# Output projection and norm of three sixteen-head stages, moved into the exponent pass and contracted over padded head rows

## The diff under test

For the stages without `mix`:

- The rows of the output weights are laid out 32 a head, with 16 of zeros, on the host. The projection reads AT in place and contracts over four groups of 128 rows. The DMAs into ATc, and ATc itself, are gone.
- The exponent pass becomes a list of steps: units, and for each chunk an "out" step (projection) two units after the chunk is complete and a "var" step (variance) two units later; those of the last chunk come after the last unit. Steps alternate between the two halves of PSUM. The later block is gone.
- Residual, squares, roots and the Newton step of the norm follow those steps on VectorE and ScalarE. In the causal stages the sum y is kept in K's place.
- Centring runs over 4 x 256 columns of weights where it ran over 2 x 256.

```diff
     "L1a": columns(("wq", 2 * 256), ("wqs", 2 * 256), ("wk", 2 * 256), ("wks", 2 * 256), ("wv", 2 * 256),
-                   ("wo", 2 * 256)),
-    "L1x": columns(("wq", 2 * 256), ("wk", 2 * 256), ("wv", 2 * 256), ("wo", 2 * 256),
+                   ("wo", 4 * 256)),
+    "L1x": columns(("wq", 2 * 256), ("wk", 2 * 256), ("wv", 2 * 256), ("wo", 4 * 256),
                    ("bq", 2), ("bk", 2), ("bv", 256), ("bo", 2), ("bow", 256)),
-    "L2a": columns(("wq", 2 * 256), ("wkd", 2 * 128), ("bkd", 2), ("wk", 256), ("wv", 256), ("wo", 2 * 256),
+    "L2a": columns(("wq", 2 * 256), ("wkd", 2 * 128), ("bkd", 2), ("wk", 256), ("wv", 256), ("wo", 4 * 256),
...
-            mid = sb("mid", [P, DH + 1], F32, part) if not mix else None
+            mid = sb("mid", [P, G4 + 1], F32, part) if not mix else None
...
+            for u in range(NU):
+                steps.append(("unit", u))
+                past = u + 1 - per_chunk
+                if past >= 2 and (past - 2) % per_chunk == 0:
+                    steps.append(("out", (past - 2) // per_chunk))
+                if past >= 4 and (past - 4) % per_chunk == 0:
+                    steps.append(("var", (past - 4) // per_chunk))
+            steps += [x for x in (("out", NCH - 1), ("var", NCH - 1)) if x not in steps]
...
+                    def rest_taken(i):
+                        if i >= 2:
+                            kind, n = steps[i - 2]
+                            if kind == "unit":
+                                pe.wait_ge(s["ex_done"].sem, s["ex_done"].at(n + 1))
+                            elif kind == "out":
+                                pe.wait_ge(s["y_ready"].sem, s["y_ready"].at(n + 1))
+                            else:
+                                pe.wait_ge(s["newton"].sem, s["newton"].at(2 * n + 1))
+
+                    def first_taken(i):
+                        if i >= 2 and steps[i - 2][0] == "unit":
+                            pe.wait_ge(s["av_free"].sem, s["av_free"].at(steps[i - 2][1] + 1))
+
...
+                    def out_rows(i, n):
+                        rest_taken(i)
+                        pe.wait_ge(s["at_done"].sem, s["at_done"].at((n + 1) * per_chunk))
+                        for o in range(DH):
+                            for g in range(G4):
+                                mm = nc.tensor.matmul(ps[:, 4 * (i % 2) + 1 + o, :], w["wo"][:, g * D + o * P:g * D + o * P + P],
+                                                      AT[:, g, chunk(n)], start=(g == 0), stop=(g == G4 - 1))
+                        mm.then_inc(s["out_ready"].sem, 1)
+
+                    def variance(i, n):
+                        rest_taken(i)
+                        pe.wait_ge(s["sq_ready"].sem, s["sq_ready"].at(n + 1))
+                        for j in range(DH):
+                            mm = nc.tensor.matmul(ps[:, 4 * (i % 2) + 1, :], c.mean, d2[:, n % 2, j, :], start=(j == 0), stop=(j == DH - 1))
+                        mm.then_inc(s["var_ready"].sem, 1)
+
+                    def begin(i):
+                        kind, n = steps[i]
+                        if kind == "unit":
+                            scores(i, n)
+                        elif kind == "out":
+                            out_rows(i, n)
+                        else:
+                            variance(i, n)
+                    begin(0)
+                    for i, (kind, n) in enumerate(steps):
+                        if kind == "unit" and completes(i):
+                            values(i, n)
+                        if i + 1 < NS:
+                            begin(i + 1)
+                        if kind == "unit" and not completes(i):
+                            values(i, n)
 
...
+                    def exponents(i, u):
+                        bank = 4 * (i % 2)
                         act.wait_ge(s["st_done"].sem, s["st_done"].at(u + 1))
                         if u >= 2:
                             act.wait_ge(s["av_done"].sem, s["av_done"].at(u - 1))
-                        nc.scalar.activation(PT[kparts, u % 2, :, 0:width], ps[kparts, 4 * (u % 2):4 * (u % 2) + 4, 0:width], ACT.Exp, scale=scale)\
+                        nc.scalar.activation(PT[kparts, u % 2, :, 0:width], ps[kparts, bank:bank + 4, 0:width], ACT.Exp, scale=scale)\
                             .then_inc(s["ex_done"].sem, 1)
+
+                    def squares(n):
+                        act.wait_ge(s["y_ready"].sem, s["y_ready"].at(n + 1))
+                        if n >= 2:
+                            act.wait_ge(s["var_ready"].sem, s["var_ready"].at(n - 1))
+                        nc.scalar.activation(d2[:, n % 2, :, :], y[:, 0:DH, chunk(n)], ACT.Square).then_inc(s["sq_ready"].sem, 1)
+
+                    def roots(i, n):
+                        bank = 4 * (i % 2) + 1
+                        act.wait_ge(s["var_ready"].sem, s["var_ready"].at(n + 1))
+                        if n >= 2:
+                            act.wait_ge(s["x_ready"].sem, s["x_ready"].at(n - 1))
+                        nc.scalar.activation(root[:, n % 2, :], ps[:, bank, :], ACT.Ln, bias=c.eps).then_inc(s["ln_ready"].sem, 1)
+                        act.wait_ge(s["ln_ready"].sem, s["ln_ready"].at(n + 1))
+                        nc.scalar.activation(root[:, n % 2, :], root[:, n % 2, :], ACT.Exp, scale=-0.5).then_inc(s["exp_ready"].sem, 1)
+                        act.wait_ge(s["exp_ready"].sem, s["exp_ready"].at(n + 1))
+                        nc.scalar.activation(square[:, n % 2, :], root[:, n % 2, :], ACT.Square).then_inc(s["root_ready"].sem, 1)
+
+                    for i, (kind, n) in enumerate(steps):
+                        if kind == "unit":
+                            exponents(i, n)
+                        if i and steps[i - 1][0] == "out":
+                            squares(steps[i - 1][1])
+                        if kind == "var":
...
+                    def residual(i, n):
+                        cols = chunk(n)
                         dve.wait_ge(s["out_ready"].sem, s["out_ready"].at(n + 1))
-                        o_ps = ps[:, 4 + 2 * (n % 2):6 + 2 * (n % 2), :]
+                        o_ps = ps[:, 4 * (i % 2) + 1:4 * (i % 2) + 3, :]
                         if out_bias:
                             link(nc.vector.scalar_tensor_tensor(y[:, 0, cols], o_ps[:, 0, :], w["bo"][:, 0:1], c.xT[:, 0, cols],
                                                                 ALU.add, ALU.add))
                             nc.vector.scalar_tensor_tensor(y[:, 1, cols], o_ps[:, 1, :], w["bo"][:, 1:2], c.xT[:, 1, cols],
                                                            ALU.add, ALU.add).then_inc(s["y_ready"].sem, 1)
                         else:
-                            nc.vector.tensor_tensor(y[:, :, cols], o_ps, c.xT[:, :, cols], ALU.add).then_inc(s["y_ready"].sem, 1)
-                    norm.dve(dve, produce)
+                            nc.vector.tensor_tensor(y[:, 0:DH, cols], o_ps, c.xT[:, :, cols], ALU.add).then_inc(s["y_ready"].sem, 1)
+
+                    def normed(i, n):
+                        V2 = nc.vector
+                        t, r = newton[:, n % 2, :], root[:, n % 2, :]
+                        dve.wait_ge(s["root_ready"].sem, s["root_ready"].at(n + 1))
+                        V2.scalar_tensor_tensor(t, ps[:, 4 * (i % 2) + 1, :], EPS, square[:, n % 2, :], ALU.add, ALU.mult)\
+                            .then_inc(s["newton"].sem, 1)
+                        dve.wait_ge(s["newton"].sem, s["newton"].at(2 * n + 1))
+                        V2.scalar_tensor_tensor(t, t, -3.0, r, ALU.add, ALU.mult).then_inc(s["newton"].sem, 1)
+                        dve.wait_ge(s["newton"].sem, s["newton"].at(2 * n + 2))
+                        V2.scalar_tensor_tensor(c.xT[:, :, chunk(n)], y[:, 0:DH, chunk(n)], -0.5, t.unsqueeze(1).broadcast_to([P, DH, CH]),
+                                                ALU.mult, ALU.mult).then_inc(s["x_ready"].sem, 1)
+
+                    for i, (kind, n) in enumerate(steps):
+                        if kind == "unit" and completes(i):
+                            divided(i, n)
+                        if i + 1 < NS and steps[i + 1][0] == "out":
+                            residual(i + 1, steps[i + 1][1])
+                        if kind == "unit" and not completes(i):
+                            divided(i, n)
+                        if kind == "var":
+                            normed(i, n)
```

More of the change, by code:

```diff
@@ L1097, in _ @@
                         link = Chain(dve, s["dve_chain"])
-                        centre(nc, link, w["wo"], DH, mid, w["bo"] if out_bias else None, w["bow"] if out_bias else None)
+                        centre(nc, link, w["wo"], G4, mid, w["bo"] if out_bias else None, w["bow"] if out_bias else None)
                         s["dve_chain"].base += link.n
@@ L1264, in heads_stage, with completes @@
                 s[k].base += n
-        ATc = sb("ATc", [P, DH, T])
+        steps = []
+        if mix:
```

(115 more changed lines are left out.)

9 lines of the change are left out of this document (5 added, 4 removed).

## The computation

```python
x = _layernorm(x + _L1_attn_ref(x, ...), axis=-1)     # L1a
x = _layernorm(x + _L1_xattn_ref(x, ctx_768, ...), axis=-1)   # L1x
...
x = _layernorm(x + _L2_attn_ref(x, ...), axis=-1)     # L2a

q = q.reshape(B, Lq, N_HEADS, HEAD)
...
scores = jnp.einsum('bqhd,bkhd->bhqk', q, k) * scale
weights = jax.nn.softmax(scores, axis=-1)
out = jnp.einsum('bhqk,bkhd->bqhd', weights, v).reshape(B, Lq, D)
return out @ w_o + b_o
```

## The kernel as it stood

| | us |
|---|---|
| median of 3 runs | 3094.4 |
| the profiled execution's own time | 3096.21 |
| its span | 3094.4 |
| TensorE busy, whole span | 2262.6 (73%) |
| VectorE busy, whole span | 1718.1 (56%) |
| ScalarE busy, whole span | 973.3 (31%) |
| L1a, 800 to 891 us: TensorE, VectorE, ScalarE busy | 74.45, 44.49, 46.14 |
| L1a, 891 to 920 us: the same | 23.54, 12.90, 12.97 |
| L1x, 1024 to 1075 us: the same | 41.90, 33.58, 28.73 |
| L1x, 1075 to 1104 us: the same | 24.09, 13.64, 12.26 |
| L2a, 1588 to 1680 us: the same | 74.77, 44.49, 46.29 |
| L2a, 1680 to 1710 us: the same | 24.09, 14.32, 12.97 |

### One profiled run, no edit

How to read it: one execution, slowest core, us unless ns; L and a number is a source line. 1 busy time by engine, 2 the same in 40 slices (tenths; PEclk the granted TensorE clock), 3 DMA queues, 4 the chain that set the end, 5 groups by cost and what they waited for, 6 DMA issues and landing times. The chain is left out here.

```text
span 3094.4 us, 37080 instructions
## 1 busy us (share of the span) xinstructions
PE 2262.6 (73%) x13361; PEld 1476.9 (48%) x13361; DVE 1718.1 (56%) x4380; ACT 973.3 (31%) x1717; POOL 823.6 (27%) x770
## 2 busy tenths in 40 slices
PE   6877699888877754767687673666677776677886
PEld 3544388635534431552354333555566655535332
DVE  3754200157645565335674765567777776527486
ACT  0233122210330421222024561334444443324343
POOL 1000200130000007341000005766766666203000
PEclk9998599899988867887899886888888888789898
DMA  7200345336007144544300115211111121100000
GB/s 184 66 20 0 112 156 184 124 88 162 16 20 189 28 162 151 192 157 121 62 11 19 68 53 117 52 44 50 51 45 50 46 56 43 42 29 1 0 0 27
DMA packets 126825, 232.15 MB, mean 75 GB/s; under 512 B 38777, under 2 KB 76537, under 8 KB 122560
## 3 DMA queue, kind: packets, MB, share of 16 engines
q1 hardware_dynamic: 73552, 125.12, 14.1%
q0 software_dynamic: 51952, 100.65, 11.0%
q10 hardware_dynamic: 1152, 4.19, 0.3%
HBM read 245.59 MB, written 66.72 MB: 101 GB/s over the span
## 5 line engine op out<-in xcount | busy, mean ns | idle before, releaser
L2935 POOL DMA_INDIRECT L2f_G<-in_L2f_table,L2f_idx x512 | 533.0, 1041 | 281.6 <-issue 158.1
L2992 PE MATMUL psum<-L2f_G,L2f_diag 128*128 128x256 f32 x768 | 254.9, 499 | 252.4 <-ACT L2f_diag L3122 165.6
L2992 PEld LDWEIGHTS psum<-L2f_G,L2f_diag 128*128 128x128 f32 x768 | 189.4, 254 | 310.1 <-ACT L2f_diag L3122 181.3
L3256 DVE CUSTOM_DVE_ANT_0 L2f_junk<-L2f_G,L2f_X 128x256 bf16<-128x256 f32 x512 | 184.3, 421 | 12.8 <-issue 5.1
L2392 POOL DMA_INDIRECT picks_x<-L1f_rows,L1f_put x64 | 70.7, 1104 | 240.0 <-ACT L1f_rows L2482 220.8
L1165 PE MATMUL psum<-constb 128*128 128x256 bf16 x512 | 92.2, 286 | 55.6 <-PEq L977 20.9
L3122 ACT ACTIVATE L2f_diag<-const,L2f_actd 128x128 f32<-128x128 f32 x400 | 123.8, 388 | 19.5 <-DVE L2f_actd L3270 9.9
L2969 PE MATMUL psum<-xT,L2f_mw 128*128 128x256 f32 x512 | 125.5, 389 | 0.6 <-issue 0.6
L1651 PE MATMUL psum<-L0f_xeT,L0f_we 128*128 128x256 f32 x480 | 107.8, 383 | 0.9 <-DVE L0f_xeT L1686 0.9
L2969 PEld LDWEIGHTS psum<-xT,L2f_mw 128*128 128x128 f32 x512 | 100.0, 196 | 15.4 <-issue 1.1
L1664 PE MATMUL psum<-L0f_we,L0f_h 128*128 128x256 f32 x480 | 106.1, 379 | 0.0
(11 more groups left out here) (664 smaller groups left out, 4990.7 us busy)
## 6 DMA issues: line engine op xcount, KB each, us to landing
L1f_we<-in_L1f_w SPq DMA_DIRECT2D x32, 384.0 KB, 13.1
picks_x<-zeros SPq DMA_DIRECT2D x16, 544.0 KB, 8.9
L1f_xe<-picks_x SPq DMA_DIRECT2D x32, 272.0 KB
picks_y<-zeros SPq DMA_DIRECT2D x16, 512.0 KB, 6.4
L2f_G<-in_L2f_table,L2f_idx POOLq DMA_INDIRECT x512
slots_x<-zeros POOLq DMA_DIRECT2D x8, 512.0 KB, 7.5
L1f_wb<-in_L2x_w SPq DMA_DIRECT2D x1, 4096.0 KB
L1f_g<-picks_y ACTq DMA_DIRECT2D x8, 512.0 KB, 12.9
```

The costliest lines, as they stand in the source:

```text
L2935: nc.gpsimd.indirect_dma_start(out=G[:, h, k, :], out_offset=None, in_=ins["L2f_table"], in_offset=bass.IndirectOffsetOnAxis(ap=IDX[:, t, ...
L2992: mm = nc.tensor.matmul(ps[:, MIX + t % 2, 0:D], diag[:, i % 2, k, :], row[:, D:2 * D], start=(h == 0 and k == 0), stop=(h == HEADS - 1 an ...
L3256: e = VE.tensor_tensor_reduce(out=junk[:, k, :], in0=row[:, 0:D], in1=X[:, t % 3, :], scale=1.0, scalar=0.0, op0=ALU.mult, op1=ALU.add, ac ...
```

## A guess before measuring

TensorE was taken to bound the exponent pass in the two causal stages. Ends -66, projection and variance +77, handovers +5, centring +1 made +17, less 1 for L1x: about 3110 us, between 3098 and 3122.

## Measured

Run time went up by 0.73%.

The kernel after takes 3110.6 us (median of 42 runs) where the one before takes 3086.3 us (42 runs). The ratio is 1.0073, 95% interval 1.0057 to 1.0088: slower by 22.5 us (18 to 27). The profiled execution has a span of 3113.1 us.

The account below looks back on a forecast made before the run.

Parts of the forecast that it names:

- That TensorE bounds the pass, so that inserted work costs its own length.: Exponent pass of the causal stages: ScalarE waits 1.06 us a unit for scores, so work put on TensorE costs its length.
- The way that was named to the other side: Insertions fill waits the busy pass hides: 3 us absorbed a chunk, cost falls to 50 us, kernel ends at 3079 us.
- 77 us for nine chunks of projection and variance at 8.6 us, inside the passes.: Three chunks of each stage inside the pass: projection 6.9 us and variance 1.7 a chunk, 77 us added.
- 5 us for handovers: Inserted steps in the passes: units wait for VectorE's residual and the Newton step, 0 to 1 us a chunk, 5 in all.
- less 1 us absorbed by idle time in L1x: L1x's pass: about 0.3 us of idle a unit absorbs some of the added work, 1 us taken off the sum.
- 66 us back at the ends: Stage ends: only the last chunk's work stays, some 19 to 20 us, giving back about 24, 18 and 24 us.
- 1 us for centring over twice the columns.: Weights summed over 1024 columns, not 512, on VectorE before rope or key evictions: at most 1 us a stage, partly hidden.

Follow-up runs that it names:

- the unpadded, spaced variant: Kernel after, but projection in the pass over two groups fed by the DMAs, projection steps later, variance two steps after projection in L1x too; ratio 1.0021 (0.9995 to 1.0047).

## Review

### Why the prediction was right, and where its terms were off

The forecast was 3110 us against 3094 before, 16 us slower; measured was a ratio of 1.0073 (1.0057 to 1.0088), 22.5 us slower. Direction and mechanism held, the size was too small by about 6 us. That the measured median of 3110.6 us falls on the forecast is luck: the kernel before had a median of 3086.3 us over the same runs, 8 us below the base of the forecast, and this hid the miss.

Below, a stage's pass is the time from the first score of its exponent pass to the last division, and its end the time from there to the next stage; the three changed stages are L1a, L1x and L2a, and a "record" is half of a float32 matmul, as the trace shows it.

**The main cause.** The projection contracts over four groups of 128 rows in place of two, half of them zeros, and three of its four chunks now stand in a pass that TensorE bounds. With only two of the four groups contracted (half of the heads left out of the sum) and all else as in the changed kernel, the time fell from 1.0073 to 0.9936 of the kernel before, 42 us, and passes and ends of the three stages from 363.0 to 320.8 us in sum (338.8 before the change). The padding alone costs more than the whole loss.

**That TensorE bounds the pass, so that inserted work costs its own length.** Right. The prediction read this from ScalarE's idle time before each unit (1.06 us, ended by TensorE) and from mask matmuls with no idle time before them. After the change the projection step in the pass took 7.13 us and ScalarE waited 9.22 us; with half the matmuls it took 3.70 us and L1a's pass was 10.2 us shorter, three times 3.4. The way that was named to the other side, 3 us a chunk absorbed by idle time, did not happen at all. It leaned on a wait of TensorE for the transpose once a unit; the trace before has one in L1x (0.21 us a unit), but in L1a only one of 0.21 us at the very start, and TensorE was busy there for 76.45 of the pass's 82.3 us.

**77 us for nine chunks of projection and variance at 8.6 us, inside the passes.** Right as a price of the matmuls. The passes grew by 86.4 us in all, which leaves 9.0 us.

**5 us for handovers, where an inserted step breaks the alternation of the two PSUM halves, less 1 us absorbed by idle time in L1x.** Mis-sized: it measured 9.0 us, 1.0 us for each of nine chunks on average (3.2, 1.7 and 4.1 us in L1a, L1x and L2a; that L1x has the least fits the absorption, but no run tests it). In L1a's pass TensorE waited 0.45 us for a transpose that VectorE starts only after the residual, 0.47 us for the Newton step, and 0.16 and 0.18 us for exponents and squares. The four make 1.3 us, above the 0 to 1 us that was set for a chunk.

**66 us back at the ends, where one chunk is left of four.** Mis-sized for L1x. The ends fell by 23.1, 14.8 and 24.3 us, 62.2 in all, where 24, 18 and 24 were set. The last chunk's projection was put at 6.9 us and took 8.80 us, in L1a and in L1x alike, and in L1x its variance took 3.56 us where 2.3 were set: the granted clock was 0.81 over the two projections and 0.54 over that variance, after TensorE had sat idle for 1.71, 2.43 and 2.81 us. The records were priced at the pitch of a running stream, though the trace before already had sixteen records in 9.57 us after 12.20 us of idle time.

**1 us for centring over twice the columns.** Not seen: the way from the first memset of K to the first score took 149.7 us in L1a before and after, and in L1x it was 2.3 us shorter after.

**What the two halves of the change did.** Reading in place with the projection still after the pass measured 1.0043 (the three stages +13.9 us): it shortens TensorE's wait ahead of the projection from 12.2 to 1.9 us in L1a, but in L1x only from 5.9 to 2.7 us, and pays four times 3.44 us in each. Moving the work into the pass added some 10 us more by the sums (363.0 against 352.7 us; the intervals of the two ratios overlap, so this rests on the traces). Three chunks left L1a's end, which fell from 45.1 to 20.1 us, and came back as 28.8 us in its pass: TensorE was the bound in the block that they left as well (busy for 37.13 of 42.2 us there), so they gained nothing by the move and each paid a microsecond of handovers. With the projection unpadded in the pass, its transfers given time to land and its variance two steps later, the kernel measured 1.0021 (0.9995 to 1.0047): level with before. The same with the projection two units after its chunk, so that TensorE had to wait for the transfers (3.92 us for the first chunk of L1a), measured 1.0143. So neither half won by itself here, and both together summed to more (363.0 us) than either (352.7 and, with the transfers given time, 343.8 us). A matmul of 512 float32 columns takes two records at a pitch of 0.43 us, 0.86 us in all, and the same whether half of its rows are zeros (16 records in 7.13 us) or none (8 records of the unpadded projection in the pass in 3.67 us). The Trainium skill, "FP8 and Floating Point Precision", section "TensorE Precision Notes", counts four passes through the array for a true float32 matmul; the trace agrees, as 0.86 us is 4 x 512 columns at 2.4 GHz.

**Left open.** The unpadded variant whose variance came one unit after the projection in L1x, and not two, summed to 20 us over the kernel before in its trace, and to 0 to 15 us by its timed runs. Its trace shows the difference in stages that it doesn't touch, which took 1070.5 us where the trace before had 1087.4; why they did, and why its pass of L1x began at a granted clock of 0.70 (0.84 in the changed kernel), stays open. Other orders on VectorE, with the transpose ahead of the residual, weren't tried.

### What to carry to other kernels

Overlap is worth what the receiving stage has idle on the engine that the moved work needs: read that engine's waits in the pass, not the average. Where it had next to none, moving work there came out level at best in these runs (1.0021), and any padding that the move brings is paid in full: price the doubled contraction (3.44 us a chunk here) before counting the transfers that it saves. Where a transfer feeds an interleaved step, give it time to land; otherwise the wait costs the clock of the matmuls behind it as well (3.92 us of waiting here, and eight records in 6.63 in place of 3.70 us).

### What the runs showed of the hardware

- Waits of 3 to 4 us on TensorE nearly doubled the price of the work behind them. With the unpadded projection in the pass, 3.92 us of waiting for DMAs was followed by eight records in 6.63 us at a granted clock of 0.54, so mostly at the lower of the two levels (1.2 GHz); without a wait eight records took 3.70 us at 1.00 (2.4 GHz), and after 0.33 or 1.34 us of waiting 3.67. Four variance records took 3.75 us after 3.00 us of idle, against 1.95. The Trainium skill, "TensorE: Matmul & The Clock Gate", in its section "Loop structure matters more than you think", gives a wait for a DMA ahead of each matmul as the bad loop, since the matmul then runs cold; this trace agrees.
- The same idle length did not always lead to the same clock. In the changed kernel the four variance records took 3.56 us after 2.81 us of idle time at L1x's end, and 1.96 us after the same 2.81 us at L2a's end. At L1a's end they took 1.96 us after 2.50 us in the changed kernel (granted clock 1.00), and 3.44 us after the same 2.50 us (0.54) in the unpadded, spaced variant, where the projection ahead of them had run at 0.54 too. So a gap of 2.5 to 2.8 us can't be priced by its length: either outcome occurred, 1.6 us apart.
- The stages from L2x up to L3x, which the change doesn't touch, took from 1070 to 1102 us in the six other traces and 1087 us before, a spread of 32 us and so larger than the effect itself. One trace's span therefore can't show the change; the sums over the three stages were read beside the ratios of many runs.
